# Two Mamba directions and a feed-forward block: the first front's weights loaded first, two places for its taps, and three transfers moved in SyncE's order

### Which function is being tuned?

```python
# one direction (q = 0 forward, q = 1 reversed); di = 512, 16 states, rank 32
xh, z  = split(in_w @ x)                       # 2 x 512 channels
xc     = silu(conv4(xh) + conv_b)              # 4 causal taps for each channel
dt, B, C = split(xproj_w @ xc)                 # 32, 16, 16 rows
delta  = softplus(dt_w @ dt + dt_b)
h[t]   = h[t-1] * exp(delta * A) + delta * B * xc     # A = -exp(A_log)
y      = sum_over_states(h * C) + xc * D
out    = out_w @ (y * silu(z))
# both directions together
x = layernorm(x + concat(out_0, out_1))
x = layernorm(x + w_down @ (silu(w_gate @ x) * (w_up @ x)))   # weights int32 / 127
```

### What does the change do?

The loads of `x_in`, `in_w` and the convolution's weights that the first front reads are issued first and have a semaphore of their own. The scaling of the convolution's weights comes first on VectorE, and the exponential of `A_log` moves to the tick of the first P. In the first front, the taps of odd blocks go into `dd` in place of `tmp4`. In all halves, B's first rows are asked for at tick 26 in place of 28, the next `x_in` at tick 28 in place of 25, and the store of the output at tick 23 in place of 21.

```diff
+        def tap_place(c, b):
+            return dd[:, :, :, :].rearrange("p a w t -> p (a w) t") if early(c, 0) and b % 2 else tmp4
...
-            for q in (1, 0):
-                sp.dma_start(x_in[:, q, :, :], ...).then_inc(s_x[q], 16)
...
+            load_x(0)
+            load_small(0, *small[0], s_w_first)
             for q in range(NQ):
-                for dst, src, how in small:
-                    sp.dma_start(dst[:, q, :, :], src[q].rearrange(how, p=P)).then_inc(s_w_small, 16)
+                load_small(q, *small[3], s_w_first)
+                sp.dma_start(conv_bs[:, q, :], conv_b[q]).then_inc(s_w_first, 16)
+            load_small(0, *small[1], s_w_small)
+            for q in range(NQ):
                 sp.dma_start(dt_w[HP * q:HP * q + R, :], dt_wT[q]).then_inc(s_w_small, 16)
-                for dst, src in ((conv_bs, conv_b), (dt_bs, dt_b), (d_skip, Dp)):
+                for dst, src in ((dt_bs, dt_b), (d_skip, Dp)):
                     sp.dma_start(dst[:, q, :], src[q]).then_inc(s_w_small, 16)
             sp.dma_start(a_neg[:, :, :, :], A_log).then_inc(s_w_small, 16)
+            load_small(1, *small[0], s_w_small)
+            load_x(1)
+            load_small(1, *small[1], s_w_small)
+            for q in range(NQ):
+                load_small(q, *small[2], s_w_small)
...
-                    if "front" in parts and k in (28, 29, 30):
-                        load_rows(un, qn, *((0, 0), (1, 0), (0, 1))[k - 28], early(c, 0))
-                    if "ffn" in parts and hh == 1 and k == NORM2_APPLY + 3 or "tail" in parts and k == NORM2_APPLY + 3:
+                    if "front" in parts and k in (26, 29, 30):
+                        load_rows(un, qn, *{26: (0, 0), 29: (1, 0), 30: (0, 1)}[k], early(c, 0))
+                    if "ffn" in parts and hh == 1 and k == NORM2_APPLY + 5 or "tail" in parts and k == NORM2_APPLY + 5:
...
-                    if "scan" in parts and k == Z_TICK[3] + 1 and not (isinstance(c, int) and c == CH - 1):
+                    if "scan" in parts and k == Z_TICK[3] + 4 and not (isinstance(c, int) and c == CH - 1):
                         filled(sp, MiscJob(c, hh, "Z3", CH))
...
         def _(pe):
-            pe.wait_ge(s_prep, 1)
-            pe.wait_ge(s_w_small, 16 * (2 * 8 + 3))
+            pe.wait_ge(s_w_first, 16 * 5)
...
                 def xproj():
                     j = job("P")
+                    if early(c, 0):
+                        pe.wait_ge(s_prep, 1)
+                        pe.wait_ge(s_w_small, 16 * 14)
...
         def _(act):
-            act.wait_ge(s_w_small, 16 * (2 * 8 + 3))
-            nc.scalar.activation(a_neg[:, :, :, :], a_neg[:, :, :, :], ACT.Exp).then_inc(s_a, 1)
-            act.wait_ge(s_prep, 1)
+            act.wait_ge(s_conv_w, 1)
             act.wait_ge(s_zero, 6 + NF)
...
                 def taps(b, ks):
+                    place = tap_place(c, b)
                     if ks[0] == 0:
                         act.wait_ge(s_halo, n + 1)
-                        if not (early(c, 0) and b == 0):
-                            act.wait_ge(s_conv, n)
+                        if not (early(c, 0) and b < 2):
+                            act.wait_ge(s_conv, n - 1 if early(c, 0) else n)
...
+                def weights_exp():
+                    act.wait_ge(s_w_small, 16 * 14)
+                    nc.scalar.activation(a_neg[:, :, :, :], a_neg[:, :, :, :], ACT.Exp).then_inc(s_a, 1)
+                    act.wait_ge(s_prep, 1)
...
+                        if k == P_TICK and early(c, 0):
+                            weights_exp()
...
         def _(dve):
-            dve.wait_ge(s_w_small, 16 * (2 * 8 + 3))
+            dve.wait_ge(s_w_first, 16 * 5)
+            nc.vector.tensor_scalar(conv_ws[:, :, :, :], conv_ws[:, :, :, :], 0.5, None, ALU.mult)
+            nc.vector.tensor_scalar(conv_bs[:, :, :], conv_bs[:, :, :], 0.5, None, ALU.mult).then_inc(s_conv_w, 1)
+            dve.wait_ge(s_w_small, 16 * 14)
             nc.vector.tensor_scalar(in_w[:, :, :, DI:], in_w[:, :, :, DI:], 0.5, None, ALU.mult)
-            nc.vector.tensor_scalar(conv_ws[:, :, :, :], conv_ws[:, :, :, :], 0.5, None, ALU.mult)
-            nc.vector.tensor_scalar(conv_bs[:, :, :], conv_bs[:, :, :], 0.5, None, ALU.mult)
```

More of the change, by code:

```diff
@@ L236, in mamba_pair_ffn_kernel @@
         s_w_small = sem("small_weights_loaded")
+        s_w_first = sem("first_weights_loaded")
+        s_conv_w = sem("conv_weights_scaled")
         s_prep = sem("small_weights_scaled")
@@ L330, in _, with load_x, load_small @@
             ]
-            for q in (1, 0):
+            def load_x(q):
                 sp.dma_start(x_in[:, q, :, :], xT[q, :, 0:T].rearrange("(k p) t -> p k t", p=P)).then_inc(s_x[q], 16)
+            def load_small(q, dst, src, how, signal):
+                sp.dma_start(dst[:, q, :, :], src[q].rearrange(how, p=P)).then_inc(signal, 16)
+            load_x(0)
+            load_small(0, *small[0], s_w_first)
             for q in range(NQ):
-                for dst, src, how in small:
-                    sp.dma_start(dst[:, q, :, :], src[q].rearrange(how, p=P)).then_inc(s_w_small, 16)
+                load_small(q, *small[3], s_w_first)
+                sp.dma_start(conv_bs[:, q, :], conv_b[q]).then_inc(s_w_first, 16)
+            load_small(0, *small[1], s_w_small)
+            for q in range(NQ):
                 sp.dma_start(dt_w[HP * q:HP * q + R, :], dt_wT[q]).then_inc(s_w_small, 16)
-                for dst, src in ((conv_bs, conv_b), (dt_bs, dt_b), (d_skip, Dp)):
+                for dst, src in ((dt_bs, dt_b), (d_skip, Dp)):
                     sp.dma_start(dst[:, q, :], src[q]).then_inc(s_w_small, 16)
             sp.dma_start(a_neg[:, :, :, :], A_log).then_inc(s_w_small, 16)
+            load_small(1, *small[0], s_w_small)
[3 more added lines that the diff above has]
+                load_small(q, *small[2], s_w_small)
             sp.dma_start(ident[:, :], ident_in).then_inc(s_w_small, 16)
@@ L650, in taps @@
                     for k in ks:
-                        nc.scalar.activation(tmp4[:, k, :], xh[:, b % 2, k:k + T], ACT.Identity,
+                        nc.scalar.activation(place[:, k, :], xh[:, b % 2, k:k + T], ACT.Identity,
                                              bias=conv_bs[:, qn, b:b + 1] if k == TAPS - 1 else 0.0,
@@ L828, in conv_add @@
                     pool.wait_ge(s_taps, TAPS * (n + 1))
-                    nc.gpsimd.tensor_tensor(tmp4[:, 0:2, :], tmp4[:, 0:2, :], tmp4[:, 2:4, :], ALU.add).then_inc(s_pairs, 1)
+                    place = tap_place(c, b)
+                    nc.gpsimd.tensor_tensor(place[:, 0:2, :], place[:, 0:2, :], place[:, 2:4, :], ALU.add).then_inc(s_pairs, 1)
                     pool.wait_ge(s_pairs, n + 1)
-                    nc.gpsimd.tensor_tensor(xh[:, b % 2, 0:T], tmp4[:, 0, :], tmp4[:, 1, :], ALU.add).then_inc(s_conv, 1)
+                    nc.gpsimd.tensor_tensor(xh[:, b % 2, 0:T], place[:, 0, :], place[:, 1, :], ALU.add).then_inc(s_conv, 1)
                 def xc_silu(b):
```

### What did one profiled run look like?

The page is one execution under the profiler, slowest core; times in us unless marked ns, Lnnn a source line. Parts: engine busy times, 40 slices in busy tenths (PEclk is TensorE's granted clock), DMA queues, the critical chain, the costliest instruction groups (busy, mean ns, idle before and its releaser), DMA issues.

```text
span 4596.7 us, 60452 instructions
## 1 busy us (share of the span) xinstructions
PE 3753.5 (82%) x14592; PEld 2079.1 (45%) x14592; DVE 4307.7 (94%) x4541; ACT 2937.7 (64%) x6242; POOL 3813.3 (83%) x2380
## 2 busy tenths in 40 slices
PE   2445888888888888988889888888888888888889
PEld 0112544445444454544445444545445454444466
DVE  2999999999999999999999999999999999999961
ACT  4656666666676676666667666667666666766531
POOL 4878888889888888988889888889888888888741
PEclk7667999999999998999999999999999999999999
DMA  3544556445455544555555455554545565454532
GB/s 121 159 143 125 164 152 177 147 125 163 139 164 160 165 142 132 154 151 166 169 151 145 138 148 155 168 166 142 145 137 162 155 173 161 127 155 134 164 98 82
DMA packets 332575, 680.81 MB, mean 148 GB/s; under 512 B 87105, under 2 KB 88385, under 8 KB 332161
## 3 DMA queue, kind: packets, MB, share of 16 engines
q1 hardware_dynamic: 332160, 676.19, 50.2%
HBM read 583.58 MB, written 92.27 MB: 147 GB/s over the span
## 4 chain that ended last, share of the span: by engine, by line
DVE 56%; issue 19%; PE 14%; ACT 4%; POOL 4%; DMA 1%; DVEq 1%; SPq 1%; ACTq 0%; POOLq 0%
DVE dA L931 27%; DVE states L941 20%; PE misc L472 11%; PE y L472 3%; DVE hid L963 2%; POOL states L817 2%; DVE misc L977 1%; DVE stats L898 1%; ACT dA L628 1%; DMA dd_scratch<-dd 1%; DVE xc L915 1%; DVE misc L970 1%; POOL tmp L829 1%; DVE xn L910 1%; DVE zs L957 1%
## 5 line engine op out<-in xcount | busy, mean ns | idle before, releaser
L817 POOL TENSOR_TENSOR states<-dd_rep,b_rep 128x1024 f32<-128x1024 f32 x1024 | 2406.4, 2362 | 374.2 <-PE y L472 280.0
L931 DVE TENSOR_TENSOR_SCAN dA<-dA,carry,states 128x512 f32<-128x512 f32 x2048 | 2586.8, 1277 | 22.7 <-ACT dA L628 15.3
L628 ACT ACTIVATE dA<-dd_rep,a_neg 128x512 f32<-128x512 f32 x2048 | 1330.2, 683 | 926.1 <-DVE states L941 889.0
L472 PE MATMUL misc<-xnT,gate_up_w 128*128 128x256 f32 x6144 | 1407.5, 387 | 9.8 <-ACT xnT L721 8.0
L472 PEld LDWEIGHTS misc<-xnT,gate_up_w 128*128 128x128 f32 x6144 | 1168.4, 193 | 389.1 <-issue 218.5
L941 DVE TENSOR_TENSOR states<-dA,c_rep 128x1024 f32<-128x1024 f32 x1024 | 1233.7, 1205 | 0.2 <-ACT carry L613 0.2
L472 PE MATMUL y<-states,fold 128*32 128x512 f32 x4096 | 653.6, 768 | 504.7 <-DVE states L941 504.5
L472 PE MATMUL misc<-down_w,hid 128*128 128x512 f32 x1536 | 687.9, 595 | 0.8 <-DVE xn L910 0.8
L472 PE MATMUL misc<-x_in,in_w 128*128 128x512 f32 x1024 | 549.7, 664 | 128.5 <-DVE xn L910 94.9
L472 PEld LDWEIGHTS y<-states,fold 128*32 128x32 f32 x4096 | 125.1, 126 | 896.5 <-DVE states L941 501.7
L472 PEld LDWEIGHTS misc<-down_w,hid 128*128 128x128 f32 x1536 | 289.6, 190 | 368.4 <-issue 351.4
(11 more groups left out here) (62 smaller groups left out, 2962.2 us busy)
## 6 DMA issues: line engine op xcount, KB each, us to landing
dd_rep<-dd_scratch SPq DMA_DIRECT2D x4096, 64.0 KB, 2.1
gate_up_w<-gu_scratch SPq DMA_DIRECT2D x384, 512.0 KB, 4.5
dd_scratch<-dd SPq DMA_DIRECT2D x128, 512.0 KB, 5.5
b_rep<-bc_scratch SPq DMA_DIRECT2D x256, 128.0 KB, 3.2
c_rep<-bc_scratch SPq DMA_DIRECT2D x256, 128.0 KB, 3.2
x_in<-xT_dram SPq DMA_DIRECT2D x32, 512.0 KB, 4.3
res<-x_dram SPq DMA_DIRECT2D x16, 1024.0 KB, 6.4
out_dram<-xn SPq DMA_DIRECT2D x32, 512.0 KB, 3.6
```

Of the source, the lines that this page charges most:

```text
L472: return nc.tensor.matmul(out_, lhsT, rhs, start=(k == 0), stop=(k == n - 1), skip_group_check=True)
L628: nc.scalar.activation(dA[:, k % 2, j, :], dd_rep[:, r, 0, :], ACT.Exp, scale=a_neg[:, hh, BLK * b + r, 2 * p + j:2 * p + j + 1]).then_inc ...
L817: nc.gpsimd.tensor_tensor(states[:, k % SLOTS, :, :], dd_rep[:, r, 1, :].unsqueeze(1).broadcast_to([P, 2, T]), b_rep[:, 2 * p:2 * p + 2, : ...
L931: last = nc.vector.tensor_tensor_scan(dA[:, k % 2, j, :], dA[:, k % 2, j, :], states[:, k % SLOTS, j, :], carry[:, hh, BLK * b + r, n1:n1 ...
```

### What were the times without the change?

| what | value |
|---|---|
| median of 3 runs | 4598.42 us (4594.83 to 4605.49) |
| the profiled execution | 4598.51 us, its span 4596.7 us |
| granted TensorE clock, mean | 0.910 |
| VectorE (DVE) busy | 4307.7 us, 94% |
| GpSimd (POOL) busy | 3813.3 us, 83% |
| TensorE (PE) busy | 3753.5 us, 82% |
| ScalarE (ACT) busy | 2937.7 us, 64% |

### What was predicted before the run?

VectorE was taken to bound the kernel, with chains through other engines setting the span before the first scan and in the last 200 us. 4598.4 - 11.4 - 1.3 - 2 gave about 4584 us, 8 times in 10 between 4576 and 4592.

### What happened to the run time?

About level: a run takes 0.23% less time than it did.

| what | before | after |
|---|---|---|
| median, 11 runs each | 4596.35 us (4590.35 to 4608.27) | 4588.57 us (4578.99 to 4594.39) |
| ratio | | 0.9977, interval 0.9966 to 0.9987 |
| span of the profiled execution | 4596.7 us | 4588.7 us |
| first scan starts | 97.39 us | 85.53 us |

The ratio is worth 10.6 us (0.0023 of 4596.35), between 6.0 and 15.6; the medians are 7.8 us apart. The executions of one kernel differ by 15 and 18 us among themselves in these two sets, and by 27 us in a later set of 20 runs of the kernel before, so single times say little here.

A forecast was written before the change was run, and what follows sets the result against it.

The forecast's parts named there:

- Weights first brings 11.4 us: Head: the first matmul, waiting only for the first front's loads, comes at an estimated 8.5 us, 11.4 us sooner.
- the forecast 1.5 us: First front's loads: of six issues of about half a microsecond, one was expected to take 1.5 us.
- Two places for the taps bring 1.3 us: First front, second block: two of four taps run before the first block's sum, shortening this link by about 1.3 us.
- has long slack before the first xproj: Head: scaling in_w's second half and A moves behind the first loads, with long slack before the first xproj.
- Blocks 2 and 3 gain nothing: First front, third and fourth block: no gain, since ScalarE runs the tanh of the block before ahead of their taps.
- B's rows, asked for two ticks sooner, bring 2 us: All halves: GpSimd waited 42.6 us for B's rows, VectorE only 3.9 us for GpSimd; given 2 us.
- The way to the other side: Loop: earlier B's rows and the moved x_in load delay ScalarE's exponentials' inputs 0.8 us in 32 halves, ending at 4610 us.
- the gain is over 0.2%: Whole kernel: faster by over 0.2%, chance 0.86; within 0.2%, 0.11; slower, 0.03.

### Why the prediction came out as it did

The main cause of the gain is that the first front's weights are loaded first. The first matmul waited for all small loads and the scaling of A until 19.89 us, and now waits for six loads until 8.73 us. That is 11.16 us of the 11.86 us by which the first scan comes sooner (97.39 to 85.53 us). With the changes to the head (all before the first scan) and none of the three moves in SyncE's order, the kernel kept the gain, at 0.9969 of the kernel before (0.9955 to 0.9982). Below, a front is the work ahead of a half's scans (a half is one direction's share of a chunk of 512 tokens), X is TensorE's first projection in it, and P is xproj, the projection behind the convolution's taps.

- **"Weights first brings 11.4 us": right, its size partly by luck.** It brought 11.16. The estimate set 1.5 MB at 276 GB/s plus 3 us of start and landing, hence 8.5 us, and it was 8.73. But 276 GB/s is a mean over 10 us of which the first two moved almost nothing (14 GB/s, and then 342). In the changed kernel the queue moved 11 GB/s up to 2 us, 250 up to 4, 413 up to 6 and 164 up to 8.73. What the profile names as the last to land is no large load but the second 2 KB load of the convolution's bias, issued at 3.46 us, and no issue took the forecast 1.5 us (the longest took 0.88). A rate taken too low and a landing taken too short offset each other. VectorE is the busy engine, but it has no scan to do before 97 us, so the head's chain passes whole to the end: the last half and what follows it took 297.38 us before and 296.93 after.
- **"Two places for the taps bring 1.3 us": right mechanism, size off by half.** A second place lets block 1's first two taps run before block 0's sum is there. The two places brought 0.67 us (14.18 us from the first tap to block 1's sums with one place, 13.51 with two). What failed is the step that the scaling of `in_w`'s second half and of A, moved behind, "has long slack before the first xproj", taken to mean that it costs nothing. The scaling of `in_w` did not delay P by its result, but by running at the wrong time: it took 20.31 to 21.54 us on VectorE, and GpSimd's multiplication beside it took 1.97 us in place of 1.26. With the scaling held back until block 1's sums, the multiplication took 1.27 us and the sums came after 12.89 us, 1.29 under one place. With an overlap shorter by chance, in the kernel without the moves, it took 1.72 us and the sums came after 13.26 us. So the 1.3 us were there and half of them was lost to this overlap. The scaling of A had no slack at all: it is what released P, ending at 44.28 us, 0.09 behind GpSimd's last multiplication, which was the other thing that P needed.
- **"Blocks 2 and 3 gain nothing": right.** The last sums of blocks 1 and 2 started 7.62 us apart before (37.15 to 44.77) and after (25.04 to 32.66), since ScalarE's order puts the tanh of the block before ahead of their taps.
- **"B's rows, asked for two ticks sooner, bring 2 us": not seen.** GpSimd's wait for them fell from 42.6 to 2.3 us between 500 and 4200 us, but the kernel before with only the three moves took 4600.43 us against 4601.23, ratio 1.0002 (0.9991 to 1.0013). VectorE's waits in the loop were 36.5 us against 35.0: its 3.9 us for GpSimd had gone, and its wait for ScalarE's exponentials had grown from 11.5 to 16.4. Nor were the 3.9 us tied to B's rows: in two more kernels with the moves GpSimd waited 4.2 and 2.5 us for the rows, and VectorE still 2.4 and 4.4 us for GpSimd. GpSimd's time went into its wait for TensorE to free its tiles, 251.8 us where it was 219.7. An effect of 2 us either way is inside the interval and stays open.
- **The way to the other side, the moved loads delaying what the exponentials read by 0.8 us a half, 25 us in all: did not come.** The load of x_in did slow down, from 4.3 to 8.2 us until landing, but no engine waited for it in any of the traces. ScalarE waited for the spread delta, from 500 to 4200 us, 2.5 us before and 16.8 us with the head alone, both without the moves, and with them 4.4 us after, 8.7 us with the moves alone, 7.9 us with one place for the taps and 28.4 us with the scaling held back. So this wait can reach the forecast size, as it did in one execution of 4600.88 us, but six traces do not tie it to the moves.
- **The total.** 11.4 + 1.3 + 2 was forecast and 11.16 + 0.67 + 0 is what the head's parts add to, near the measured 10.6 us (6.0 to 15.6). In the two traces the 11.86 us are 11.16, 0.30 (X's first four matmuls took 3.70 us and then 3.40) and 0.65 for block 1's sums, less 0.25 that were lost from there to the first scan, 0.17 of them in P. That the gain is over 0.2%, given 0.86, is left open: the interval goes from 0.13% to 0.34%. The profiled execution after was only 7.97 us shorter, since its 27 middle halves took 4.96 us more. I had suspected the moves, and the runs do not bear that out. The same stretch took 3658.35 us in the kernel before, 3665.34 with the head alone, 3659.20 with the moves alone, and 3659.04 and 3671.93 in two more kernels with both. It varies by 13.6 us, with VectorE's waits between 500 and 4200 us (35.0 us of them where it is shortest, 45.1 where it is longest), and in these traces not with the order of SyncE alone. Where the loop jumps back VectorE idled for 16.4 to 18.6 us in the three kernels with both the new head and the moves, and for 12.5 to 13.0 us in the other three, so a cost of a few microseconds of the two together is not excluded, and the cause of the 4.96 us stays open.

### What carries over to other kernels?

Before the busiest engine has its first work, the chain of loads is worth its full length: let the first instruction wait only for what it reads, and issue that first. When setup work is moved out of the head, look at what it will run beside, because an instruction whose result has slack can still hold up another engine. A wait of an engine with spare time is priced by what the busiest engine waits for after it is gone, and where executions of one kernel differ by 15 to 27 us, a change of 10 is read from the stretch it acts on.

### What did the runs show of the hardware?

**VectorE and GpSimd at once.** Timeline at the scaling of A, of the kernel before:

```profile
19.62 0.22 DVE L891 TENSOR_SCALAR a_neg<-a_neg 128x128 f32<-128x128 f32 x1
```

and of the kernel after:

```profile
42.93 1.26 POOL L865 TENSOR_TENSOR xc<-xc,xh 128x512 f32<-128x512 f32 x1 [1.40 <-ACT xc L683]
43.09 1.19 DVE L921 TENSOR_SCALAR a_neg<-a_neg 128x128 f32<-128x128 f32 x1 [21.55 <-ACT a_neg L687]
```

This scaling took 0.22 us in the kernel before with GpSimd idle, and 1.19 us here, ending at 44.28 us, 0.09 after GpSimd's multiplication. At 20.31 us it was the other way: VectorE had started first, and GpSimd's instruction lasted 0.71 us longer, ending 1.12 us after VectorE's, close to its own 1.26. With the head alone GpSimd's started later and lasted 0.46 us longer, and again ended 1.12 us after VectorE's. The ends fit an instruction that, second to start, stands still until the first has ended. The Trainium skill, "SBUF — State Buffer", section "SBUF: two separate sides", says that the two engines share a pair of ports as an exclusive lock, held for a whole instruction by whichever starts first, where VectorE's instruction is in a two-port mode, or has two inputs in SBUF (the on-chip memory) while GpSimd's reads it. For the scalings the traces agree, with these 0.71 and 0.97 us. For VectorE's scans and multiplications, with two inputs, no such standstill is seen in the loop: GpSimd's 1024 multiplications of 128x1024 took 2.36 us each in the mean beside a VectorE that was busy for 94% of the span, and a GpSimd instruction of that shape took 2.34 us at 30.24 us with VectorE idle.

**P's matmuls at a varying clock.** The eight matmuls of the first P (xproj) took 5.83 us before, 6.00 after, and 5.22, 6.45, 6.45 and 6.61 us in the four other kernels. The granted clock over them was 0.62 and 0.60, and in the others from 0.69 down to 0.54. TensorE had been idle for over 24 us, the stretch starts at the lower of its two levels (1.2 GHz) and rises to the higher (2.4 GHz) within it, at a moment that differs. This moves the first scan by up to 1.4 us and hid the 0.7 us that were expected there with one place for the taps and with the scaling held back; block 1's sums show them.

**ScalarE at the turn of the loop.** A turn is the place where each engine's loop over chunks ends one pass. Timeline of the kernel after at one of 13 turns, with ScalarE's branch at 3065.8 us:

```profile
3064.49 1.30 ACT L648 ACTIVATE dA<-dd_rep,a_neg 128x512 f32<-128x512 f32 x2 [0.44 <-DVE states L971]
...
3071.93 1.30 ACT L648 ACTIVATE dA<-dd_rep,a_neg 128x512 f32<-128x512 f32 x2 [6.04 <-issue]
...
3072.74 1.29 DVE L961 TENSOR_TENSOR_SCAN dA<-dA,carry,states 128x512 f32<-128x512 f32 x1 [3.27 <-ACT dA L648]
```

ScalarE's first exponential after the turn waits for nothing that the profile shows, and VectorE then waits 3.27 us for it. Between 500 and 4200 us this "issue" wait came 6 times with 25.3 us before and 11 times with 45.7 us after, 9 with 35.0 us with the head alone, 9 with 36.1 us with the moves alone, 12 with 50.6 us with one place, and 11 with 41.7 us with the scaling held back. All of those over 1 us end within 6.2 us behind a branch of ScalarE. From 3 us ahead of ScalarE's branch to 9 us behind it, summed over the 13 turns, VectorE idled for 13.0 us before and 16.4 us after, where all its waits from 500 to 4200 us sum to 35.0 and 38.7 us. The Trainium skill, "Runtime: NRT & Kernel Launch", section "Instruction fetch mechanics", says that a taken branch outside the pages held makes the engine wait for its instructions to be fetched. By that rule the stall belongs at the turn, where the trace has it. The traces agree further: at each of the first 12 turns, in all six, the queue q14 of kind "instruction" moved two or three packets of 8192 bytes between the branch and ScalarE's next instruction, which came 2.60 to 6.17 us behind the branch; at the 13th, the last pass, it moved none, and ScalarE's next instruction came after 2.62 us each time. What lengthens the stall from turn to turn was not tried.
